# Four-layer transformer on one core: up products of the last feed-forward in fours, value pieces moved into two normalisations

## The chip, the cores and the metric

The kernel runs on 1 core of one Trainium2 chip. Its time is the device time of one execution, in microseconds. Before the change the median of 3 runs is 1510.85 us (1509.21 to 1513.04).

TensorE multiplies (PE; its weight loads are PEld), VectorE (DVE) and ScalarE (ACT) read its results from eight banks of PSUM, GpSimd (POOL) works on SBUF alone, and SyncE (SP) issues the loads and stores. The five engines run their own instruction lists in order and wait for one another by semaphores.

## The reference, cut to what matters

Eight blocks of 128 tokens with 512 features pass through four layers of attention and feed-forward, each behind a layer normalisation and added to the residual `X`. Three places matter here:

- Third feed-forward: `down(silu(x Wgate) * (x Wup))`, with 1376 hidden features in eleven tiles.
- Fourth attention: grouped heads (32 query, 8 key and value heads of 128), keys and queries rotated by position, keys and values projected from a context of 1024 rows that doesn't depend on `x`.
- Last feed-forward: the 512 features are permuted, cut into 16 heads of 32, each head goes through its own `up` (32 to 128), an exact Gelu and its own `down` (128 to 32), and the result is permuted back.

```
t = t[:, perm].reshape(b * l, h, d)
t = jnp.einsum('bhd,hdm->bhm', t, up)
t = jax.nn.gelu(t, approximate=False)
t = jnp.einsum('bhm,hmd->bhd', t, down)
```

## The kernel before, in words

Every value that TensorE multiplies is split into a high and a low part, and a product is three matmuls: high by high, high by low, low by high (`mm3`, L412, L416, L417). ScalarE makes the high part while it copies out of PSUM, DVE subtracts it to make the low part.

Weights come in units of 128x512. SP loads a unit into one of five stage slots, ScalarE makes its high part in a ring of ten slots (`hi.upto`, L1162), GpSimd its low part (`lo.upto`, L1005). A slot of the ring is free again when TensorE counts `w_used` up, which rides on a later matmul (`owed`). The constants `U_...` number the units in the order in which they are loaded.

The context's keys and values for the fourth attention are made long before, in 32 pieces of twelve matmuls (`kv_pe` on TensorE, `kv_act` on ScalarE, which copies a piece to `kvs`, and `store_kv` on SP, which stores it to DRAM). Pieces 0 to 23 lie in the second layer. Pieces 24 to 31 are the second half of the values; their four units stand behind those of the third feed-forward. Before the change 24 and 25 are made behind the third feed-forward, 26 in the middle of the fourth attention's normalisation, 27 to 31 behind it.

A normalisation (`ln_pe`, `ln_act`, `ln_dve`) goes block by block: DVE normalises a block to `xn`, TensorE transposes it in four parts (L479) into one of two banks, ScalarE copies the high part (L488), DVE makes the low part (L461). TensorE's transposes of block b wait for the low part of block b-2. The fourth attention's starts behind a mask that SP loads and DVE compares.

Behind that normalisation come five query products (`queries3`), and on DVE first the rotation of the keys (`rope_keys`, L1788 and L1790), then that of each query (`rope_queries`, L1802 and L1804); GpSimd adds the halves (L1113). The scores (L2296) start when four queries and the keys are there.

The last feed-forward works on eight tiles (four groups of 128 features by two halves of 512 tokens), numbered 0 to 7; tile o feeds the up products 4o to 4o+3, one for each 32 rows. The stations of a product n are: TensorE permutes the tile with a one-hot matrix (`permuted`, L2345 and L2346, eight matmuls); ScalarE and DVE split it (`tile_hi`, L1471, `tile_lo`, L1855); TensorE makes the up product from 32 rows (L412 to L417); ScalarE applies Gelu (L1485); DVE casts the high part `gel_h` (L1881); GpSimd subtracts for the low part `gel_l` (L1153); TensorE adds the down product (L2373 to L2375, three matmuls) to the output of tile o; behind the fourth, ScalarE and DVE split that output (`last_hi`, L1479, `last_lo`, L1875). `gel`, `gel_h` and `gel_l` have two buffers each. TensorE's list has up product n, then down product n-2; a new tile is permuted behind each of the first five up products. The tail (L2383, L2384) permutes back and DVE adds to `X`.

Of the kernel before, what the change touches and what calls it, by code (L numbers as in the profile page):

```python
# [21 lines left out]
P = 128  # L22
# [23 lines left out]
U_L2F = U_L2X + 10  # L46
U_V3B = U_L2F + 3 * len(FT)
U_L3X = U_V3B + 4
# [50 lines left out]
def lay_out(i):  # L99
# [20 lines left out]
    units += [wo[j] for j in range(4)]  # L120
    zeros = np.zeros((D, P - FT[-1]), np.float32)
# [70 lines left out]
def program(nc, d, out):  # L192

    with ExitStack() as ctx:
# [166 lines left out]
        t2h, t2l = xTh_b, xTl_b  # L361
# [300 lines left out]
        def kv_pe(t, upto):  # L662

            while next_kv[0] < upto:
                i = next_kv[0]
                next_kv[0] += 1
                u = unit_kv(i)
                if i == 0:
                    t.wait_ge(c_lo, KT)
                if i >= 2:  # L670
                    t.wait_ge(c_ev, i - 1)
                o = bank_kv(i)[:]
                if i < 16:
# [12 lines left out]
                ins.then_inc(c_pj, 1)  # L686
                if i < 16 and i % 2:
                    owed[0] += 1
                if i in (23, 31):
                    owed[0] += 4  # L690
# [71 lines left out]
        def unit_kv(i):  # L762

            if i < 16:
                return U_K3 + i // 2 + (i >= 4)
            return U_V3 if i < 24 else U_V3B
# [5 lines left out]
        def kv_act(a, upto):  # L772

            while done_kv[0] < upto:
                i = done_kv[0]
                a.wait_ge(c_pj, i + 1)
                if i >= 2:
                    a.wait_ge(*free_kv(i - 2))
                nc.scalar.activation(kvs[:, i % 2, :], bank_kv(i)[:], ACT.Copy).then_inc(c_ev, 1)
                done_kv[0] += 1  # L780
# [93 lines left out]
        def _(sp):  # L874
# [58 lines left out]
            def store_kv(i):  # L933

                sp.wait_ge(c_ev, i + 1)
                nc.sync.dma_start(raw_kv(i), kvs[:, i % 2, :]).then_inc(s_kv[i % 2], 16)
# [37 lines left out]
            for i in range(24, N_KV):  # L974
                store_kv(i)
# [26 lines left out]
        def _(g):  # L1002
# [90 lines left out]
            for gr in range(16):  # L1093
# [5 lines left out]
                if 4 <= gr < 10:  # L1099
                    lo.upto(U_L2F + gr - 3)  # L1100

            ln_pool(g, LN_L2F[0])
            lo.upto(U_V3B)
# [45 lines left out]
            for n in range(32):  # L1149
# [3 lines left out]
                nc.gpsimd.tensor_tensor(gel_l[:, n % 2, :], gel[:, n % 2, :], f32(gel_h[:, n % 2, :]), ALU.subtract).then_inc(z_gl, 1)  # L1153
# [3 lines left out]
        def _(a):  # L1157
# [223 lines left out]
            for l in range(2, N2 + 6):  # L1381
# [10 lines left out]
                if l >= 8 and l % 4 == 0:  # L1392
# [5 lines left out]
                    if 4 <= gr < 10:  # L1398
                        hi.upto(U_L2F + gr - 3)
# [9 lines left out]
            ln_act(a, LN_L2F[1], xTh_b)  # L1409
            u = U_L2F  # L1410
            hi.upto(u + RING)
            for i, group in enumerate(FGROUPS):
                for f in group:
                    for half in range(2):
# [7 lines left out]
                        if half == 0:  # L1422
                            hi.upto(min(u + RING, U_V3B))
                    u += 2
                high2(2 * group[-1] + 1, group, i)
                hi.upto(min(u + RING, U_V3B))
# [41 lines left out]
            def tile_hi(n):  # L1468
                a.wait_ge(z_t, n + 1)
                c = slice(n % 2 * HALF, (n % 2 + 1) * HALF)  # L1470
                nc.scalar.activation(tTh[:, n // 2, c], bank[n % 4][:], ACT.Copy).then_inc(z_th, 1)  # L1471
# [22 lines left out]
        def _(v):  # L1494
# [357 lines left out]
            def tile_lo(n):  # L1852
                v.wait_ge(z_th, n + 1)
                c = slice(n % 2 * HALF, (n % 2 + 1) * HALF)
                nc.vector.tensor_tensor(tTl[:, n // 2, c], bank[n % 4][:], f32(tTh[:, n // 2, c]), ALU.subtract).then_inc(z_tl, 1)  # L1855
# [21 lines left out]
            for n in range(32):  # L1877
# [3 lines left out]
                nc.vector.tensor_copy(gel_h[:, n % 2, :], gel[:, n % 2, :]).then_inc(z_gh, 1)  # L1881
                if n < 5:
                    tile_lo(n + 3)
# [9 lines left out]
        def _(t):  # L1893
# [345 lines left out]
            ln_pe(t, LN_L2F[1])  # L2239
            t.wait_ge(ln_lo, B * (LN_L2F[1] + 1))  # L2240
            u = U_L2F
            for i, group in enumerate(FGROUPS):
                for f in group:
                    for half in range(2):
                        n = 2 * f + half
                        if n >= 2:
                            t.wait_ge(g_h, n - 1)
                        for j in range(2):
# [87 lines left out]
            def permuted(n):  # L2336

                if n >= 4:
                    t.wait_ge(z_tl, n - 3)
                c = slice(n % 2 * HALF, (n % 2 + 1) * HALF)  # L2340
                for k in range(KT):
# [3 lines left out]
                    nc.tensor.matmul(bank[n % 4][:], w, xTh_b[:, k, c], start=k == 0, stop=False)  # L2345
                    ins = nc.tensor.matmul(bank[n % 4][:], w, xTl_b[:, k, c], start=False, stop=k == KT - 1)  # L2346
                ins.then_inc(z_t, 1)

            for n in range(3):
                permuted(n)  # L2350
            uh, ul = unit(U_L3F)
            for n in range(34):
                if n < 32:
                    i4, half, gr = n // 8, n // 4 % 2, slice(32 * (n % 4), 32 * (n % 4) + 32)
                    if n % 4 == 0:
                        t.wait_ge(z_tl, n // 4 + 1)
                    if n >= 2:
                        t.wait_ge(z_g, n - 1)
                    w, c = slice(i4 * P, (i4 + 1) * P), slice(half * HALF, (half + 1) * HALF)
                    mm3(bank[4 + n % 2][:], uh[gr, w], ul[gr, w], tTh[gr, i4, c], tTl[gr, i4, c], True, True).then_inc(z_up, 1)  # L2360
                    if n < 5:
                        permuted(n + 3)
                m = n - 2
                if m >= 0:
                    o = m // 4
                    if m == 0:
                        t.wait_ge(z_dn, 1)
                    if m % 4 == 0 and o >= 2:
                        t.wait_ge(z_ol, o - 1)
                    t.wait_ge(z_gl, m + 1)  # L2370
                    hh = 4 * (m // 8) + m % 4
                    dst = bank[6 + o % 2][:]
                    nc.tensor.matmul(dst, down_h[:, hh, :], gel_h[:, m % 2, :], start=m % 4 == 0, stop=False)  # L2373
                    nc.tensor.matmul(dst, down_l[:, hh, :], gel_h[:, m % 2, :], start=False, stop=False)
                    nc.tensor.matmul(dst, down_h[:, hh, :], gel_l[:, m % 2, :], start=False, stop=m % 4 == 3).then_inc(z_dp, 1)  # L2375
# [29 lines left out]
```

## Time and profile before

| What | us |
|---|---|
| median of 3 runs | 1510.85 |
| lowest and highest | 1509.21, 1513.04 |
| the profiled execution's own time | 1513.07 |
| its span, first to last instruction | 1511.1 |
| busy in it: PE, DVE, ACT, POOL | 1366.1, 966.1, 595.7, 529.4 |

The mean granted clock of TensorE over the span is 0.951 of full speed; in any one stretch it is one of two levels, 1.2 and 2.4 GHz, and a mean between them is a share of time at each. Busy time of TensorE counts overlapped matmuls, so what one costs is the distance between two starts. In timeline rows the columns are start, duration, engine, line, operation, what it writes and reads, shape, count, and in brackets the idle time of the engine just before with what ended it.

### The profile page before, as it was taken

How to read it: one execution, taken by the hardware profiler on the slowest of the kernel's cores; microseconds unless marked ns; L12 is line 12 of the kernel's file. 1: busy time of each engine (PE TensorE's matmuls, PEld its weight loads, DVE VectorE, ACT ScalarE, POOL GpSimd, SP SyncE). 2: the span in 40 equal slices, each digit the busy share in tenths (PEclk: the TensorE clock that was granted, in tenths of full speed). 3: DMA queues.
4: the chain of work that ended last, by engine and by line, in shares of the span. 5: the costliest groups of instructions: out<-in, count | busy, mean ns of one | idle time of the engine just before them, and what ended most of it. 6: DMA issues, size and time to landing. Idle time of an engine off the chain costs nothing.

```text
span 1511.1 us, 20683 instructions
## 1 busy us (share of the span) xinstructions
PE 1366.1 (90%) x6966; PEld 1020.6 (68%) x6966; DVE 966.1 (64%) x2126; ACT 595.7 (39%) x1605; POOL 529.4 (35%) x531
## 2 busy tenths in 40 slices
PE   2888877888998999989999889999999999998798
PEld 1555544666677777667877677777777787776555
DVE  6999956587432688832222666777777777776633
ACT  2777762361222345432212224444344443443331
POOL 5001003532222444132211354454454544543163
PEclk9999976998997999989999999999999999999799
DMA  5211112312121000011110231111211111100001
GB/s 163 57 43 30 33 32 91 104 63 82 44 77 49 1 15 29 1 42 43 42 42 15 91 105 35 49 36 50 64 56 49 36 49 63 57 22 1 7 1 56
DMA packets 54251, 72.76 MB, mean 48 GB/s; under 512 B 6130, under 2 KB 24818, under 8 KB 54148
## 3 DMA queue, kind: packets, MB, share of 16 engines
q1 hardware_dynamic: 53168, 70.20, 14.8%
q8 instruction: 57, 0.93, 0.2%
q10 hardware_dynamic: 980, 1.25, 0.2%
q14 instruction: 46, 0.38, 0.1%
HBM read 56.75 MB, written 10.49 MB: 44 GB/s over the span
## 4 chain that ended last, share of the span: by engine, by line
PE 65%; DVE 18%; issue 6%; POOL 5%; ACT 3%; DMA 2%; SPq 1%; POOLq 0%; DVEq 0%; ACTq 0%
PE bank L412 16%; PE bank L417 14%; PE bank L416 14%; PE bank L2318 3%; PE bank L2296 2%; PE bank L2211 2%; PE bank L2193 2%; DVE topv L1534 2%; DVE xn L1804 1%; DVE top L1528 1%; PE bank L2305 1%; PE bank L479 1%; DVE bank L1826 1%; DVE xn L1790 1%; DMA ring_l<-k 1%
## 5 line engine op out<-in xcount | busy, mean ns | idle before, releaser
L1005 POOL TENSOR_TENSOR ring_l<-stage,ring_h 128x512 fp32r<-128x512 f32 x133 | 179.0, 1364 | 236.4 <-ACT ring_h L1162 236.4
L412 PE MATMUL bank<-xTh_b,ring_h 128*128 128x512 f32 x464 | 191.0, 412 | 2.9 <-issue 1.5
L416 PE MATMUL bank<-xTl_b,ring_h 128*128 128x512 f32 x464 | 185.1, 399 | 0.0
L417 PE MATMUL bank<-xTh_b,ring_l 128*128 128x512 f32 x464 | 184.9, 399 | 0.0
L1113 POOL TENSOR_TENSOR q<-xn 128x512 f32<-128x512 f32 x64 | 82.3, 1285 | 221.0 <-DVE xn L1804 221.0
L412 PE MATMUL bank<-ring_h,o3h 128*128 128x512 f32 x256 | 125.5, 490 | 0.8 <-issue 0.8
L1444 ACT ACTIVATE probsT<-bank 128x512 f32<-128x512 f32 x64 | 38.3, 599 | 205.5 <-PE bank L2305 205.5
L1453 ACT ACTIVATE probs<-bank,nbias 128x128 f32<-128x128 f32 x256 | 90.7, 366 | 54.3 <-DVE nbias L1828 54.3
L412 PEld LDWEIGHTS bank<-xTh_b,ring_h 128*128 128x128 f32 x464 | 88.6, 191 | 23.3 <-issue 4.5
L417 PEld LDWEIGHTS bank<-xTh_b,ring_l 128*128 128x128 f32 x464 | 88.2, 190 | 21.7
L416 PEld LDWEIGHTS bank<-xTl_b,ring_h 128*128 128x128 f32 x464 | 88.7, 191 | 18.6
L417 PE MATMUL bank<-ring_h,o3l 128*128 128x512 f32 x256 | 101.0, 395 | 0.0
L416 PE MATMUL bank<-ring_l,o3h 128*128 128x512 f32 x256 | 100.1, 391 | 0.0
L1162 ACT ACTIVATE ring_h<-stage 128x512 fp32r<-128x512 f32 x133 | 79.2, 628 | 35.1 <-DMA stage<-in_units_dram 18.8
L1804 DVE TENSOR_TENSOR xn<-bank,sinT 64x512 f32<-64x512 f32 x128 | 88.1, 688 | 1.7
L1838 DVE TENSOR_TENSOR o3l<-bank,o3h 128x512 fp32r<-128x512 f32 x64 | 44.3, 691 | 61.3 <-ACT o3h L1463 61.3
L1818 DVE TENSOR_TENSOR X<-X,bank 128x512 f32<-128x512 f32 x64 | 44.0, 687 | 54.1 <-PE bank L417 53.6
L1758 DVE TENSOR_TENSOR hid<-silu,bank 128x512 f32<-128x512 f32 x22 | 15.1, 688 | 97.7 <-PE bank L417 97.7
L1138 POOL TENSOR_TENSOR probs<-probs,rsums 128x512 f32<-128x512 f32 x64 | 67.2, 1050 | 17.6 <-DVE rsums L1834 17.6
L2296 PEld LDWEIGHTS bank<-k,q 128*128 128x128 f32 x512 | 66.8, 191 | 7.7 <-issue 2.4
L2318 PE MATMUL bank<-probsT,v 128*128 128x512 f32 x128 | 66.1, 597 | 4.1 <-ACT probsT L1444 4.1
L2296 PE MATMUL bank<-k,q 128*128 128x128 f32 x512 | 67.5, 274 | 1.1 <-POOL q L1113 1.1
(323 smaller groups left out, 3324.9 us busy)
## 6 DMA issues: line engine op xcount, KB each, us to landing
stage<-in_units_dram SPq DMA_DIRECT2D x133, 256.0 KB, 3.1
ring_l<-k SPq DMA_DIRECT2D x64, 64.0 KB, 2.1
raw_k<-kvs SPq DMA_DIRECT2D x16, 256.0 KB, 2.1
raw_v<-kvs SPq DMA_DIRECT2D x16, 256.0 KB, 2.0
kraw<-raw_k SPq DMA_DIRECT2D x16, 256.0 KB, 3.4
v<-raw_v SPq DMA_DIRECT2D x16, 256.0 KB, 2.9
stage<-in_context_dram SPq DMA_DIRECT2D x8, 256.0 KB, 2.9
mask<-in_mask_row_dram SPq DMA_DIRECT2D x8, 256.0 KB, 3.1
```

The costliest lines, as they stand in the source:

```text
L412: ins = nc.tensor.matmul(out_ap, wh, mh, start=start, stop=False)
L416: nc.tensor.matmul(out_ap, wh, ml, start=False, stop=False)
L417: return nc.tensor.matmul(out_ap, wl, mh, start=False, stop=stop)
L1005: nc.gpsimd.tensor_tensor(ring_l[:, place_of(u), :], stage[:, u % STAGE, :], f32(ring_h[:, place_of(u), :]), ALU.subtract).then_inc(w_lo, 1)
L1113: nc.gpsimd.tensor_tensor(dst, xn[:, (at - 1) % 2, :], xn[:, 2 + (at - 1) % 2, :], ALU.add).then_inc(a3_ad, 1)
L1138: nc.gpsimd.tensor_tensor(pb, pb, rsums[:, n % 4, :].unsqueeze(2).to_broadcast((P, 4, P)), ALU.mult).then_inc(a3_pn, 1)
L1162: nc.scalar.activation(ring_h[:, place_of(u), :], stage[:, u % STAGE, :], ACT.Copy).then_inc(w_hi, 1)
L1453: ins = nc.scalar.activation(probs[:, n % 3, c], bank[n % 2][:, c], ACT.Exp, bias=nbias[:, n % 4, r:r + 1], scale=-1.0, accum_out=psums[:, ...
L1804: ins = nc.vector.tensor_tensor(xn[to, 2 + i % 2, :], src[fro, :], sinT[to, c], ALU.mult)
L1838: nc.vector.tensor_tensor(o3l[:, m % 2, :], bank[3 + m % 2][:], f32(o3h[:, m % 2, :]), ALU.subtract).then_inc(a3_ol, 1)
L2296: ins = nc.tensor.matmul(bank[n % 2][:, r * P:(r + 1) * P], q3[:, r, c], k3[:, c], start=True, stop=True)
L2318: nc.tensor.matmul(bank[3 + m % 2][:], v3[:, m % 8, :], probsT[:, m % 3, :], start=True, stop=True).then_inc(a3_pv, 1)
```

## The change

Units: the four value units are loaded ahead of those of the third feed-forward instead of being shared at its end; they stand a second time (`U_V3C`) behind it.

Pieces: 24 is made at the start of the third feed-forward's normalisation, 25, 26 and 27 behind the transposes of blocks 1, 3 and 5; ScalarE copies them between its high parts into two buffers left from the second attention, and SP stores them there. 28 to 31 lie in the same way in the fourth attention's normalisation. The third feed-forward's first half now waits for four blocks instead of eight.

Last feed-forward: the four up products of a tile are issued together, part by part over the four groups of 32 rows, into banks 0 to 3. The tiles are permuted into banks 4 and 5, two instead of four. `gel` has three buffers. ScalarE's and DVE's split of a later tile stands behind every fourth Gelu and cast instead of behind each of the first five. The output's split is put where the tile was.

```diff
-U_L2F = U_L2X + 10
-U_V3B = U_L2F + 3 * len(FT)
-U_L3X = U_V3B + 4
+U_V3B = U_L2X + 10
+U_L2F = U_V3B + 4
+U_V3C = U_L2F + 3 * len(FT)
+U_L3X = U_V3C + 4
...
-        t2h, t2l = xTh_b, xTl_b
+        t2h, t2l = tTh, tTl
...
+        def held_kv(i):
+            if 24 <= i < 28:
+                return kl2[i % 2]
+            return kvs[:, i % 2, :]
...
+            load.upto(U_L2F + 6)
+            for i in range(24, 28):
+                store_kv(i)
             load.upto(U_L3X)
...
-            ln_act(a, LN_L2F[1], xTh_b)
+            for q in range(4):
+                kv_act(a, 25 + q)
+                ln_act(a, LN_L2F[1], xTh_b, 2 * q + 2, 2 * q)
...
-            kv_act(a, 26)
-            ln_act(a, LN_L3X[1], xTh_b, 4)
-            kv_act(a, 27)
-            ln_act(a, LN_L3X[1], xTh_b, 8, 4)
+            for q in range(4):
+                kv_act(a, 29 + q)
+                ln_act(a, LN_L3X[1], xTh_b, 2 * q + 2, 2 * q)
             hi.upto(U_L3X + 4)
-            kv_act(a, N_KV)
...
             for n in range(32):
-                a.wait_ge(z_up, n + 1)
-                if n >= 2:
-                    a.wait_ge(z_gl, n - 1)
-                nc.scalar.activation(gel[:, n % 2, :], bank[4 + n % 2][:], ACT.Gelu).then_inc(z_g, 1)
-                if n < 5:
-                    tile_hi(n + 3)
+                a.wait_ge(z_up, n // 4 + 1)
+                if n >= 3:
+                    a.wait_ge(z_gl, n - 2)
+                nc.scalar.activation(gel[:, n % 3, :], bank[n % 4][:], ACT.Gelu).then_inc(z_g, 1)
+                if n % 4 == 3 and n // 4 + 3 < 8:
+                    tile_hi(n // 4 + 3)
...
-                if n < 5:
-                    tile_lo(n + 3)
+                if n % 4 == 3 and n // 4 + 3 < 8:
+                    tile_lo(n // 4 + 3)
...
-            ln_pe(t, LN_L2F[1])
-            t.wait_ge(ln_lo, B * (LN_L2F[1] + 1))
+            kv_pe(t, 25)
+            ln_pe(t, LN_L2F[1], lambda b: kv_pe(t, 26 + b // 2) if b in (1, 3, 5) else None)
+            t.wait_ge(c_ev, 28)
...
-            kv_pe(t, 26)
-            ln_pe(t, LN_L3X[1], lambda b: kv_pe(t, 27) if b == 3 else None)
+            kv_pe(t, 29)
+            ln_pe(t, LN_L3X[1], lambda b: kv_pe(t, 30 + b // 2) if b in (1, 3, 5) else None)
             t.wait_ge(ln_lo, B * (LN_L3X[1] + 1))
-            kv_pe(t, N_KV)
...
+            def four_up(o):
+                t.wait_ge(z_tl, o + 1)
+                if o:
+                    t.wait_ge(z_g, 4 * o)
+                w, c = slice(o // 2 * P, (o // 2 + 1) * P), slice(o % 2 * HALF, (o % 2 + 1) * HALF)
+                for part in range(3):
+                    for q in range(4):
+                        gr = slice(32 * q, 32 * q + 32)
+                        ins = nc.tensor.matmul(bank[q][:], (uh, uh, ul)[part][gr, w], (tTh, tTl, tTh)[part][gr, o // 2, c],
+                                               start=part == 0, stop=part == 2)
+                ins.then_inc(z_up, 1)
...
+            permuted(0)
+            permuted(1)
+            four_up(0)
+            permuted(2)
+            for o in range(8):
+                one_down(4 * o)
+                one_down(4 * o + 1)
+                if o + 1 < 8:
+                    four_up(o + 1)
+                one_down(4 * o + 2)
+                one_down(4 * o + 3)
+                if o + 3 < 8:
+                    permuted(o + 3)
```

## Rows read from the trace of the kernel before

**Rows 1.** The page, the chain that ended last: shares of the span by engine.
```profile
PE 65%; DVE 18%; issue 6%; POOL 5%; ACT 3%; DMA 2%; SPq 1%; POOLq 0%; DVEq 0%; ACTq 0%
```

**Rows 2.** Timeline of PE, normalisation and start of the third feed-forward.
```profile
646.03 1.11 PE L479 MATMUL bank<-ident,xn 128*128 128x128 f32 x8 [2.71 <-DVE xn L452]
...
656.97 0.76 PE L412 MATMUL bank<-xTh_b,ring_h 128*128 128x512 f32 x1 [1.46 <-issue]
...
661.35 0.40 PE L416 MATMUL bank<-xTl_b,ring_h 128*128 128x512 f32 x1
```

**Rows 3.** Timeline of PE, fourth attention from its normalisation to its first scores.
```profile
854.26 1.11 PE L479 MATMUL bank<-ident,xn 128*128 128x128 f32 x8 [0.79 <-DVE xn L452]
...
863.92 0.63 PE L479 MATMUL bank<-ident,xn 128*128 128x128 f32 x4 [0.42 <-DVE xTl_b L461]
...
881.61 0.39 PE L412 MATMUL bank<-xTh_b,ring_h 128*128 128x512 f32 x1
...
892.81 0.40 PE L412 MATMUL bank<-xTh_b,ring_h 128*128 128x512 f32 x1
...
896.60 1.13 PE L2296 MATMUL bank<-k,q 128*128 128x128 f32 x8 [0.83 <-POOL q L1113]
```

**Rows 4.** Stretches: length; busy PE, PEld, DVE, ACT, POOL; then granted clock, DMA.
```profile
866.00:870.00 4.00, 4.00 (x11) 3.15 (x12) 3.97 (x3) 1.25 (x3) 4.00 (x3) 0.57 0.00 0
...
1444.00:1451.00 7.00, 7.00 (x26) 3.84 (x24) 2.31 (x5) 2.76 (x6) 5.00 (x5) 1.00 0.00 0
```

**Rows 5.** Timeline of POOL, last feed-forward: first three and last two low halves.
```profile
1431.12 1.26 POOL L1153 TENSOR_TENSOR gel_l<-probs,gel_h 128x512 fp32r<-128x512 f32 x1 [26.77 <-DVE gel_h L1881]
1432.74 1.29 POOL L1153 TENSOR_TENSOR gel_l<-probs,gel_h 128x512 fp32r<-128x512 f32 x1 [0.36 <-DVE gel_h L1881]
1434.40 1.30 POOL L1153 TENSOR_TENSOR gel_l<-probs,gel_h 128x512 fp32r<-128x512 f32 x1 [0.36 <-DVE gel_h L1881]
...
1487.60 1.28 POOL L1153 TENSOR_TENSOR gel_l<-probs,gel_h 128x512 fp32r<-128x512 f32 x1 [0.51 <-DVE gel_h L1881]
1489.37 1.27 POOL L1153 TENSOR_TENSOR gel_l<-probs,gel_h 128x512 fp32r<-128x512 f32 x1 [0.50 <-DVE gel_h L1881]
```

**Rows 6.** Timeline of ACT, start of the third feed-forward.
```profile
657.83 2.19 ACT L1162 ACTIVATE ring_h<-stage 128x512 fp32r<-128x512 f32 x4 [1.69 <-PE bank L412]
660.04 1.28 ACT L1419 ACT_TABLE_LOAD   x1
```

**Rows 7.** Timeline of DVE, fourth attention: rotation of keys and of the fourth query.
```profile
865.82 1.79 DVE L1788 SCALAR_TENSOR_TENSOR xn<-kraw,cosT 128x512 f32<-128x512 f32 x1
...
872.72 2.38 DVE L1790 SCALAR_TENSOR_TENSOR xn<-kraw,sinT 64x512 f32<-64x512 f32 x2
...
893.01 0.69 DVE L1802 TENSOR_TENSOR xn<-bank,cosT 128x512 f32<-128x512 f32 x1 [0.70 <-PE bank L417]
893.71 1.39 DVE L1804 TENSOR_TENSOR xn<-bank,sinT 64x512 f32<-64x512 f32 x2
```

**Rows 8.** Timeline of PE, fourth attention, behind its first scores.
```profile
905.05 1.12 PE L2305 MATMUL bank<-ident,probs 128*128 128x128 f32 x4 [3.64 <-POOL probs L1138]
```

**Rows 9.** Timeline of PE, third attention: outputs of four heads in column groups.
```profile
622.16 0.64 PE L2211 MATMUL bank<-probsT,v 128*32 128x256 f32 x8
622.61 0.61 PE L2211 MATMUL bank<-probsT,one 128*32 128x256 f32 x8
```

**Rows 10.** Timeline of DVE, last feed-forward: the second and third cast.
```profile
1431.56 1.10 DVE L1881 CAST gel_h<-probs 128x512 fp32r<-128x512 f32 x1
...
1433.57 0.75 DVE L1881 CAST gel_h<-probs 128x512 fp32r<-128x512 f32 x1 [0.31 <-PE bank L2375]
```

**Rows 11.** Timeline of PE and ACT: a permutation and the copy behind it.
```profile
1423.10 0.50 PE L2345 MATMUL bank<-xTh_b,pick 128*128 128x512 f32 x1
...
1425.25 0.60 ACT L1471 ACTIVATE tTh<-bank 128x512 fp32r<-128x512 f32 x1 [0.43 <-PE bank L2346]
```

**Rows 12.** Timeline of PE: the first matmul of the output permutation.
```profile
1493.17 0.47 PE L2383 MATMUL bank<-put,xTh_b 128*128 128x512 f32 x1 [1.50 <-DVE xTl_b L1875]
```

More of the change, by code:

```diff
@@ L120, in lay_out @@
     units += [wo[j] for j in range(4)]
+    units += [wv3[1, k] for k in range(KT)]
     zeros = np.zeros((D, P - FT[-1]), np.float32)
@@ L688, in kv_pe @@
                     owed[0] += 1
-                if i in (23, 31):
+                if i in (23, 27, 31):
                     owed[0] += 4
@@ L765, in unit_kv @@
                 return U_K3 + i // 2 + (i >= 4)
[L766 removed]
+            return U_V3 if i < 24 else U_V3B if i < 28 else U_V3C
+        def held_kv(i):
+            if 24 <= i < 28:
+                return kl2[i % 2]
+            return kvs[:, i % 2, :]
         def free_kv(i):
@@ L778, in kv_act @@
                     a.wait_ge(*free_kv(i - 2))
-                nc.scalar.activation(kvs[:, i % 2, :], bank_kv(i)[:], ACT.Copy).then_inc(c_ev, 1)
+                nc.scalar.activation(held_kv(i), bank_kv(i)[:], ACT.Copy).then_inc(c_ev, 1)
                 done_kv[0] += 1
@@ L935, in store_kv @@
                 sp.wait_ge(c_ev, i + 1)
-                nc.sync.dma_start(raw_kv(i), kvs[:, i % 2, :]).then_inc(s_kv[i % 2], 16)
+                nc.sync.dma_start(raw_kv(i), held_kv(i)).then_inc(s_kv[i % 2], 16)
             context_load(0)
@@ L973, in _ @@
                 values_load(0, half)
-            for i in range(24, N_KV):
+            for i in range(28, N_KV):
                 store_kv(i)
@@ L1099, in _ @@
                 if 4 <= gr < 10:
-                    lo.upto(U_L2F + gr - 3)
+                    lo.upto(U_V3B + gr - 3)
             ln_pool(g, LN_L2F[0])
-            lo.upto(U_V3B)
+            lo.upto(U_V3C)
             lo.upto(U_L3X)
@@ L1398, in _ @@
                     if 4 <= gr < 10:
-                        hi.upto(U_L2F + gr - 3)
+                        hi.upto(U_V3B + gr - 3)
             def high2(n, group, i):
@@ L1470, in tile_hi @@
                 c = slice(n % 2 * HALF, (n % 2 + 1) * HALF)
-                nc.scalar.activation(tTh[:, n // 2, c], bank[n % 4][:], ACT.Copy).then_inc(z_th, 1)
+                nc.scalar.activation(tTh[:, n // 2, c], bank[4 + n % 2][:], ACT.Copy).then_inc(z_th, 1)
             for n in range(3):
@@ L2247, in _ @@
                             t.wait_ge(g_h, n - 1)
+                        else:
+                            t.wait_ge(ln_lo, B * LN_L2F[1] + 4 * half + 4)
                         for j in range(2):
@@ L2336, in permuted @@
             def permuted(n):
-                if n >= 4:
-                    t.wait_ge(z_tl, n - 3)
+                if n >= 2:
+                    t.wait_ge(z_tl, n - 1)
                 c = slice(n % 2 * HALF, (n % 2 + 1) * HALF)
@@ L2344, in permuted @@
                     w = pick[:, k, n // 2 * P:(n // 2 + 1) * P]
-                    nc.tensor.matmul(bank[n % 4][:], w, xTh_b[:, k, c], start=k == 0, stop=False)
-                    ins = nc.tensor.matmul(bank[n % 4][:], w, xTl_b[:, k, c], start=False, stop=k == KT - 1)
+                    nc.tensor.matmul(bank[4 + n % 2][:], w, xTh_b[:, k, c], start=k == 0, stop=False)
+                    ins = nc.tensor.matmul(bank[4 + n % 2][:], w, xTl_b[:, k, c], start=False, stop=k == KT - 1)
                 ins.then_inc(z_t, 1)
-            for n in range(3):
-                permuted(n)
@@ L2351, in _ @@
             uh, ul = unit(U_L3F)
[L2352 to L2375, printed above, removed]
@@ new lines, in one_down @@
+            def one_down(m):
+                o, hh = m // 4, 4 * (m // 8) + m % 4
+                if m == 0:
+                    t.wait_ge(z_dn, 1)
+                if m % 4 == 0 and o >= 2:
+                    t.wait_ge(z_ol, o - 1)
+                t.wait_ge(z_gl, m + 1)
+                dst = bank[6 + o % 2][:]
+                nc.tensor.matmul(dst, down_h[:, hh, :], gel_h[:, m % 2, :], start=m % 4 == 0, stop=False)
+                nc.tensor.matmul(dst, down_l[:, hh, :], gel_h[:, m % 2, :], start=False, stop=False)
+                nc.tensor.matmul(dst, down_h[:, hh, :], gel_l[:, m % 2, :], start=False, stop=m % 4 == 3).then_inc(z_dp, 1)
```

10 lines of the change are left out of this document (5 added, 5 removed).

## The prediction

> **What bounds the kernel now.** I read the chain of the page first: two thirds of the span is TensorE [rows 1], so what counts is where that chain leaves TensorE or runs it slowly. The change touches three such places. (a) The normalisation before the third feed-forward: TensorE stands 2.71 us before the first transposes, and the products behind them start at 656.97 at the half clock; the eleventh starts only at 661.35 [rows 2]. (b) The normalisation before the fourth attention: the transposes start at 854.26, the first query product at 881.61, and most of the time between is the last five value pieces; the scores start at 896.60 [rows 3]. (c) The last feed-forward: TensorE is busy for all of 7.00 us of a stretch of 7 [rows 4]; an up product and its down product take six matmuls, and GpSimd starts one low half per such pair, at 1487.60 and 1489.37, every 1.78 us [rows 5]. Six matmuls at 0.233 us (11.2 us for 48, 881.61 to 892.81 [rows 3]) are 1.40; the other 0.38 go to the two switches between 32 rows and 128 in each pair.
>
> **Part A, third feed-forward.** Added: four pieces of 12 matmuls; 48 matmuls take 881.61 to 892.81, so a piece takes 2.80 us warm [rows 3]. Piece 24 goes into the 2.71 us of idleness: +0.1. Then come four pairs of transposes at 1.11 us (the warm pair of 646.03) and three pieces between them: 4 x 1.11 + 3 x 2.80 = 12.84, so the first product starts at 646.03 + 0.1 + 12.84 = 658.97, but warm, since dense work ended just before. Before, the eleventh product came at 661.35 instead of 656.97 + 10 x 0.233 = 659.30: 2.05 us lost to the clock, as good as a warm start at 659.02. So the four pieces cost nothing; without that cover, if they left the clock low, they would cost 2. The copies (0.60 us on ScalarE) and DVE's halves run under the pieces. What is late next is ScalarE: the ring is now filled with eight units instead of four before the first silu. Four are staged (2.19 us for four [rows 6]); the others wait for SP, whose loads stand behind the four stores, and for GpSimd's low halves. I put the first silu at 669.7 (660.2 + 2.2 for the staged, about 5.5 for the rest, which follow GpSimd's low halves and a load each, 1.28 table load [rows 6], 0.60), its product with DVE at 670.5, and TensorE wants it at 658.97 + 11.2 = 670.2: +0.3, between 0 and +2.5.
>
> **Part A, fourth attention.** Piece 28 replaces 24 and 25 ahead of the first transposes; these still start at 854.26, since the mask's load sets that. TensorE now idles about 3.5 us before them. Then again 12.84 us if warm, up to 867.1; if cold, the first pair takes about 0.9 more and the first nine matmuls of piece 29 1.7 more (866 to 870 at a granted clock of 0.57, [rows 4]): 869.7. The five pieces behind the normalisation (15.6 us) are gone from there. What is late next is not TensorE: the key rotation on DVE, which ran under the pieces from 865.82 to 875.10, 9.28 us, now stands in front of the query rotations [rows 7]. It starts some 1.4 us behind the last transposes (863.92 + 0.63 to 865.82 is 1.27 for one; here two come in a row [rows 3, 7]), at 868.5 (warm) or 871.1 (cold); + 9.28, + 4 query rotations of 2.09 (893.01 to 895.10), + 1.50 to the scores (895.10 to 896.60) gives 887.7 or 890.3. TensorE's own way would be a first query at about 870 (ring units split by ScalarE and GpSimd behind the normalisation) + 15.0 (881.61 to 896.60) = 885, so DVE binds. Gain 8.9 warm, 6.3 cold. A stop of 3.64 us is followed by transposes that take 1.12 us for four, at the half clock, where the warm eight took 1.11 [rows 2, 8], so cold is likelier: -7.2. Bounds: -5, and -11.5 if the key rotation were so fast that TensorE bound.
>
> **Part B, last feed-forward.** The ups of four heads come together, 12 matmuls, part by part over four groups of 32 rows and four banks. Nothing in the trace packs rows. The nearest row packs columns: eight records of 256 columns in 0.45 us (622.16 to 622.61 [rows 9]), where 2048 columns at 0.233 us per 512 would take 0.93: 2.1 times as fast. Bounds: 3 x 0.233 = 0.70 and 12 x 0.233 = 2.80; by that row 1.35, plus 0.38 for the switches. The page "TensorE: Matmul & The Clock Gate" of the Trainium skill (Part 3, measured speedup) gives 3.07 for four row groups, an estimate of 0.91 us, by which the sum would be under 1 us less; no run here shows it. So TensorE's part falls from 32 x 1.78 to about 8 x (1.73 + 12 x 0.233) = 36 us and no longer binds.
>
> What binds instead is the order written for ScalarE and TensorE. ScalarE copies tile o+3 right behind Gelu 4o+3; TensorE permutes that tile only behind down product 4o+3, and that waits for Gelu 4o+3, DVE's cast and GpSimd's low half. So Gelu 4o+4 (and behind ScalarE, DVE's cast 4o+4) waits until the whole group is through. For o = 0 to 4 the stages are no longer overlapped. One such period, from the group's first low half to the next group's:
> GpSimd four low halves. Each is 1.28 us, but a cast issued while GpSimd runs ends only 0.28 us behind it (1431.56 + 1.10 = 1432.66 against 1432.38; 1433.57 + 0.75 = 1434.32 against 1434.03), so starts lie 1.62 and 1.66 apart [rows 5, 10]; the second cast of a group is done before, so 1.28 + 1.64 + 1.64 + 1.28 = 5.84. Then the last down product 0.75, the permutation until ScalarE's copy 2.15 (1423.10 to 1425.25), copy 0.60 and 0.03 to DVE, DVE's low half of the tile 0.69 and of the last output 0.69 (as at 893.01; the second not in the first period), cast and start 0.50 (0.51 idle before GpSimd at 1487.60) [rows 5, 7, 11]. Sum 11.25, the first 10.5. Before, four pairs took 7.1.
> The first low half moves from 1431.12 to 1432.5: the third permutation stands behind the first four ups, which wait for tile 0. So low half number 20 (from 0) starts at 1432.5 + 10.5 + 4 x 11.25 = 1488.0; the next two groups take 6.2 and 6.56 (four times 1.64), the last 6.2 to its end: 1507.0; from there to the output permutation 2.53 as before (1489.37 + 1.27 to 1493.17 [rows 5, 12]): 1509.5 against 1493.17: +16.3. The output permutation itself is unchanged.
> The clock adds to it: behind each permutation TensorE idles 3.4 to 3.9 us, about the 3.64 after which the half clock was granted [rows 8]. Then two downs and the four ups run slow, and the permutation comes 0.95 later (two more of 0.6, less what hides behind GpSimd). Bounds 0 and 5 x 0.95 = 4.7; I take four, 3.8. B = +20.1. Lower end +11.5: no wait of casts for GpSimd (8 groups x 0.6 less) and no cold clock; upper end, ups not packed: +28 and more.
>
> One rule speaks against this part beyond that. The page "SBUF — State Buffer" of the Trainium skill (who interferes with whom) says that a DVE cast and a GpSimd operation hold a shared port exclusively, the later one blocked until the earlier ends. The trace agrees for casts behind GpSimd (the 0.28 us above); no row shows a cast ahead of it. By the rule alone, a second cast that comes first would push GpSimd back by its own 0.43 us once per group, 8 x 0.4 = 3 us more than my sum.
>
> **Sum.** +0.3 - 7.2 + 20.1 = +13.2 on the profiled execution, 1513.07 (span 1511.1 and 1.97 around it), so 1526.3. That execution lies 2.2 above the median of 1510.85; for the median I say 1524.
>
> **Rivals.**
> R1, the fours run at GpSimd's pace: the tile copies are ready when ScalarE comes to them, and the groups follow each other. For it: GpSimd's and DVE's own work is all there is then. Against: the permutation stands behind down 4o+3 in TensorE's order. It decides wherever ScalarE's wait before Gelu 4o+4 is under 1 us. Then 1432.5 + 8 x 6.56 - 0.4 + 2.53 = 1487, -6; with A -6.9: 1498. Faster.
> R2, the ups aren't run together: row groups take 0.23 us each as now. Then each period has 1.45 more behind its second down, in part cold, 28 to 38 in B: 1532 to 1542. For it: only column groups are shown to overlap. Against: the same mechanism seems at work there.
> R3, the small end: casts don't wait (they are early), the clock holds through the gaps, and the fourth attention gains 8.9: +11.5 - 8.9 + 0.3 = +2.9, 1513.8: no change that can be told.
> R4, the pieces bring nothing in the fourth attention, because queries wait for ring units that ScalarE splits only after the last copy: A +0.3 to 1, B as forecast: 1531. For it: ScalarE splits at 865.08 now, after all its halves. Against: split and low half take about 2.2 us for the first unit, and DVE is later still.
>
> **How the numbers follow.** Forecast 0.60, R1 0.08, R2 0.12, R3 0.12, R4 0.08. Under 0.3% (4.5 us) either way can't be told from no change here: 1506.3 to 1515.4. Forecast's own range is 1515.5 to 1532. Range for 8 in 10: 1511 to 1535, leaving out R1, and the upper half of R2. Faster 0.08 (R1), same 0.13 (R3 and a little), slower 0.79.
>
> **What would show it.** In the profile after: ScalarE waits 3 to 5 us before its tile copy in five places and none later; low halves of GpSimd start in groups of four, 11 us apart until the sixth group, then about 6.5; TensorE idles over 3 us behind each of permutations 3 to 7. The 12 ups start within 1.4 us. At the fourth attention the scores start 6 to 9 us earlier counted from the mask's end, with key and query rotations back to back on DVE. The third feed-forward's first product is warm and some 2 us later. The prediction is wrong if the groups of low halves follow each other at 7 us or less from the start, or if the ups take 2.8 us.

## The result, and the profile after

The changed kernel takes 1527.53 us, median of 4 runs (1523.42 to 1532.69), the kernel before 1510.84 beside it: ratio 1.0111, 95% interval 1.0078 to 1.0145: slower by 1.1%. The profiled execution took 1528.26 (span 1526.5) against 1513.07 (1511.1): 15.4 us more span. It came in 3.5 us above what was forecast for the median, inside the range.

Stage by stage, each distance taken within one trace, so that a shift of the whole cancels:

| stretch | before | after | difference |
|---|---|---|---|
| start of the span to the third attention's last projection (TensorE's work there is unchanged) | 641.67 | 640.70 | -0.97 |
| from there to the fourth attention's transposes (third feed-forward) | 212.59 | 212.35 | -0.24 |
| from there to the first scores | 42.34 | 35.87 | -6.47 |
| from there to the first low half of the last feed-forward | 534.52 | 535.47 | +0.95 |
| from there to the output permutation | 62.05 | 82.79 | +20.74 |
| from there to the end of the span | 17.9 | 19.3 | +1.4 |

The loss is one stage. GpSimd's timeline there, which answers to [rows 5] (start, us busy, line, shapes, count, then the idle time before and what ended it):

```profile
1424.39 2.60 POOL L1164 TENSOR_TENSOR gel_l<-probs,gel_h 128x512 fp32r<-128x512 f32 x2 [27.82 <-DVE gel_h L1892]
1428.15 1.28 POOL L1164 TENSOR_TENSOR gel_l<-probs,gel_h 128x512 fp32r<-128x512 f32 x1 [1.15 <-DVE gel_h L1892]
1429.79 1.28 POOL L1164 TENSOR_TENSOR gel_l<-probs,gel_h 128x512 fp32r<-128x512 f32 x1 [0.36 <-DVE gel_h L1892]
1436.14 2.67 POOL L1164 TENSOR_TENSOR gel_l<-probs,gel_h 128x512 fp32r<-128x512 f32 x2 [5.08 <-DVE gel_h L1892]
...
1449.36 2.61 POOL L1164 TENSOR_TENSOR gel_l<-probs,gel_h 128x512 fp32r<-128x512 f32 x2 [6.96 <-DVE gel_h L1892]
...
1461.14 2.61 POOL L1164 TENSOR_TENSOR gel_l<-probs,gel_h 128x512 fp32r<-128x512 f32 x2 [5.59 <-DVE gel_h L1892]
...
1473.04 2.62 POOL L1164 TENSOR_TENSOR gel_l<-probs,gel_h 128x512 fp32r<-128x512 f32 x2 [5.22 <-DVE gel_h L1892]
...
1484.84 2.61 POOL L1164 TENSOR_TENSOR gel_l<-probs,gel_h 128x512 fp32r<-128x512 f32 x2 [5.77 <-DVE gel_h L1892]
...
1491.88 1.28 POOL L1164 TENSOR_TENSOR gel_l<-probs,gel_h 128x512 fp32r<-128x512 f32 x1 [0.36 <-DVE gel_h L1892]
...
1498.45 1.28 POOL L1164 TENSOR_TENSOR gel_l<-probs,gel_h 128x512 fp32r<-128x512 f32 x1 [0.36 <-DVE gel_h L1892]
```

There are eight groups of four: 11.75, 13.22, 11.78, 11.90 and 11.80 us from one group's start to the next, with 5.08 to 6.96 us of GpSimd's time lost ahead of each; then 7.04 and 6.57, when no tile is left to permute. ScalarE says what the groups wait for (timeline of ScalarE, same kernel; L1482 is the copy of a permuted tile, L1496 the Gelu):

```profile
1425.86 0.60 ACT L1496 ACTIVATE probs<-bank 128x512 f32<-128x512 f32 x1 [6.79 <-POOL gel_l L1164]
1434.41 0.60 ACT L1482 ACTIVATE tTh<-bank 128x512 fp32r<-128x512 f32 x1 [7.95 <-PE bank L2359]
1434.91 1.57 ACT L1496 ACTIVATE probs<-bank 128x512 f32<-128x512 f32 x3
```

The group's last Gelu ends at 1426.46, the copy stands behind it until 1434.41, and the three Gelus of the next group follow at once: their ups had been ready. The five waits of this kind are 7.95, 8.77, 7.38, 7.50 and 7.40 us. TensorE's side, first around the second period, then the third four and the output permutation, which answers to [rows 12]:

```profile
1433.99 0.39 PE L2359 MATMUL bank<-xTl_b,pick 128*128 128x512 f32 x1
1437.62 0.50 PE L2386 MATMUL bank<-gel_h,down_h 128*128 128x512 f32 x1 [3.25 <-POOL gel_l L1164]
...
1440.44 0.80 PE L2373 MATMUL bank<-tTh,ring_h 32*128 32x512 f32 x4
1441.03 0.64 PE L2373 MATMUL bank<-tTl,ring_h 32*128 32x512 f32 x4
1441.46 0.63 PE L2373 MATMUL bank<-tTh,ring_l 32*128 32x512 f32 x4
...
1465.49 0.60 PE L2373 MATMUL bank<-tTh,ring_h 32*128 32x512 f32 x4
1465.92 0.41 PE L2373 MATMUL bank<-tTl,ring_h 32*128 32x512 f32 x4
1466.15 0.40 PE L2373 MATMUL bank<-tTh,ring_l 32*128 32x512 f32 x4
...
1507.18 0.76 PE L2410 MATMUL bank<-put,tTh 128*128 128x512 f32 x1 [1.50 <-DVE tTl L1886]
1507.74 0.63 PE L2411 MATMUL bank<-put,tTl 128*128 128x512 f32 x1
```

Four products of four row groups take one step: 0.23 us at the full clock (1465.92 to 1466.15), 0.43 at the half (1441.03 to 1441.46). Below, cold means at the half clock and warm at the full one. Stretches of the same kernel (length; busy PE, PEld, DVE, ACT, POOL; granted clock, DMA), the fourth attention first; the second answers to the first of [rows 4]:

```profile
853.00:866.00 13.00, 12.02 (x68) 10.08 (x68) 7.70 (x15) 6.01 (x12) 0.00 (x0) 1.00 0.51 169
866.00:870.00 4.00, 2.19 (x6) 1.76 (x7) 3.97 (x5) 2.31 (x5) 3.60 (x3) 0.80 0.55 164
...
1436.00:1449.00 13.00, 9.14 (x32) 5.80 (x32) 2.65 (x7) 3.54 (x8) 5.21 (x4) 0.74 0.00 0
1449.00:1461.00 12.00, 7.69 (x32) 4.84 (x32) 3.03 (x8) 3.37 (x8) 5.17 (x4) 0.86 0.01 3
```

In these two stretches of the last feed-forward the mean granted clock is 0.74 and 0.86, against 1.00 in the stretch of the kernel before [rows 4]. In the fourth attention TensorE's way answers to [rows 3], VectorE's to [rows 7]:

```profile
853.05 1.11 PE L481 MATMUL bank<-ident,xn 128*128 128x128 f32 x8 [3.28 <-DVE xn L454]
867.81 0.47 PE L414 MATMUL bank<-xTh_b,ring_h 128*128 128x512 f32 x1 [2.75 <-POOL ring_l L1016]
877.92 0.47 PE L414 MATMUL bank<-xTh_b,ring_h 128*128 128x512 f32 x1 [2.74 <-issue]
888.92 1.13 PE L2309 MATMUL bank<-k,q 128*128 128x128 f32 x8 [0.82 <-POOL q L1124]
```

```profile
866.55 1.66 DVE L1799 SCALAR_TENSOR_TENSOR xn<-kraw,cosT 128x512 f32<-128x512 f32 x1
...
875.73 0.69 DVE L1813 TENSOR_TENSOR xn<-bank,cosT 128x512 f32<-128x512 f32 x1
...
882.54 0.69 DVE L1813 TENSOR_TENSOR xn<-bank,cosT 128x512 f32<-128x512 f32 x1 [2.59 <-PE bank L419]
```

The key rotation takes 866.55 to 875.70 and the first query rotation follows it, as forecast; but then VectorE stands 2.59 us before the third, whose product TensorE began only at 877.92. That product was also slow: its twelve matmuls took 4.42 us (877.92 to 882.34) instead of 2.80, at a granted clock of 0.66 from 878 to 880 and 0.50 from 880 to 882.

### The profile page after: what moved, and what is told of

It reads as the page before. It is cut to its first block, busy times and chain, and to the rows that moved or that the text cites. A ratio compares the mean times of both kernels' runs of the same rounds, so it can differ in the third digit from the quotient of the medians.

```text
span 1526.5 us, 20700 instructions
## 1 busy us (share of the span) xinstructions
PE 1349.1 (88%) x6966; PEld 1014.3 (66%) x6966; DVE 968.7 (63%) x2126; ACT 595.5 (39%) x1609; POOL 534.9 (35%) x535
## 4 chain that ended last, share of the span: by engine, by line
PE 63%; DVE 19%; issue 7%; POOL 5%; ACT 3%; DMA 1%; SPq 1%; POOLq 0%; DVEq 0%; ACTq 0%
PE bank L414 15%; PE bank L419 14%; PE bank L418 14%; PE bank L2331 3%; DVE topv L1545 3%; PE bank L2309 2%; PE bank L2222 2%; DVE top L1539 2%; PE bank L2204 2%; PE bank L481 1%; DVE xn L1815 1%; PE bank L2318 1%; DVE bank L1837 1%; POOL gel_l L1164 1%; DVE xn L1801 1%
## 5 line engine op out<-in xcount | busy, mean ns | idle before, releaser
L1016 POOL TENSOR_TENSOR ring_l<-stage,ring_h 128x512 fp32r<-128x512 f32 x137 | 184.1, 1363 | 231.0 <-ACT ring_h L1173 231.0
```

The source lines that it names most:

```text
L1016: nc.gpsimd.tensor_tensor(ring_l[:, place_of(u), :], stage[:, u % STAGE, :], f32(ring_h[:, place_of(u), :]), ALU.subtract).then_inc(w_lo, 1)
```

## The experiments

**The two parts alone.** The kernel before with only the hunks of the value pieces, and with only those of the last feed-forward.

> The kernel before with the value pieces' part alone (pieces 24 to 27 in the third feed-forward's normalisation, 28 to 31 in the fourth attention's); the last feed-forward is left as it was. Theory, that the two parts add up and the pieces gave 6.5 us in the fourth attention and nothing in the third feed-forward: 5.5 to 8 us less than before, about 1504, with the last feed-forward's 62.05 us from the first low half to the output permutation unchanged. Rival 1, that the pieces only shift waits and the fourth attention's gain is given back by the first scores: 0 to 2 us less. Rival 2, that TensorE's clock later in the kernel pays for it: the same time as before, with a lower granted clock behind the fourth attention.

Measured: ratio to before 0.9956 (0.9938 to 0.9974), that is -6.7 us, between -3.9 and -9.4; from the first low half to the output permutation 62.08 us (62.05 before). The theory's 5.5 to 8 us hold as far as this can be told: the interval reaches from 3.9 to 9.4, and the medians (1508.21 and 1512.68) lie 4.5 apart. Both rivals are out. In its profiled execution the fourth attention went from transposes to scores in 38.43 us, not 35.87: there the half clock was granted behind the idle time ahead of the transposes.

> The kernel before with the last feed-forward's part alone (up products in fours, tiles permuted into two banks, three Gelu buffers). Theory, that the loss is all in this stage: 20.7 us more from the first low half to the output permutation and 1.4 us more behind it, 22 us in all, about 1533. Rival, that part of the loss comes from the two parts together (the stage entered at another clock): under 17 us more.

Measured: 1.0143 (1.0127 to 1.0159), +21.6 us; the stage took 82.3 us (1431.96 to 1514.23), 20.2 more than before, and the tail behind it 19.6, 1.6 more. So the loss is all in this part, and the parts add: -6.7 + 21.6 = +14.9, where both together gave +16.8 (11.8 to 21.9).

**The wait taken away, from either side.** First TensorE's order:

```diff
             for o in range(8):
+                if o + 3 < 8:
+                    permuted(o + 3)
                 one_down(4 * o)
...
                 one_down(4 * o + 3)
-                if o + 3 < 8:
-                    permuted(o + 3)
```

> The changed kernel with one line moved: tile o+3 is permuted ahead of the first down product of group o instead of behind its last. Theory, that ScalarE's tile copy, which stands behind the group's last Gelu, waits for a permutation that TensorE does only after the group's last down product, and that the next four's Gelu waits behind that copy: the copy's wait of 7.4 to 8.8 us goes, a group takes 6.6 to 7.7 us instead of 11.8 to 13.2, from the first low half to the output permutation it is 7 x 6.6 to 7.7 + 8.7 = 55 to 63 us instead of 82.8, and the time is 20 to 28 us under the changed kernel's, 1500 to 1508. Rival 1, that a four itself is what a group waits for, because it needs four free banks and so all four Gelus before it: a group still takes 9.5 us or more, 75 us in all, 1520. Rival 2, that the cold clock makes the groups long: 11 us a group as long as the granted clock stays at 0.86 or lower.

Measured: 0.9947 (0.993 to 0.9965), 1505.81 us, under the kernel before. Low halves of GpSimd and the output permutation in that run:

```profile
1419.78 2.61 POOL L1164 TENSOR_TENSOR gel_l<-probs,gel_h 128x512 fp32r<-128x512 f32 x2 [26.90 <-DVE gel_h L1892]
...
1427.70 1.29 POOL L1164 TENSOR_TENSOR gel_l<-probs,gel_h 128x512 fp32r<-128x512 f32 x1 [1.26 <-DVE gel_h L1892]
...
1434.30 1.30 POOL L1164 TENSOR_TENSOR gel_l<-probs,gel_h 128x512 fp32r<-128x512 f32 x1 [0.36 <-DVE gel_h L1892]
...
1441.41 1.29 POOL L1164 TENSOR_TENSOR gel_l<-probs,gel_h 128x512 fp32r<-128x512 f32 x1 [0.36 <-DVE gel_h L1892]
```

```profile
1477.46 0.47 PE L2410 MATMUL bank<-put,tTh 128*128 128x512 f32 x1 [1.50 <-DVE tTl L1886]
```

Groups of 7.92, 6.60 and 7.11 us, the stage 57.68 instead of 82.79: the theory's numbers, but for the first group, which ran at a granted clock of 0.52 (1419 to 1427). Neither rival holds: no later group takes more than 7.11 us, and the cold first one takes 7.92, not 11. The granted clock is 1.00 from 1427 to 1475, though nothing was done for it: it came back with the work. But this edit also moves TensorE's own work. The second leaves TensorE's order as it is:

```diff
-                if n % 4 == 3 and n // 4 + 3 < 8:
-                    tile_hi(n // 4 + 3)
+                if n % 4 == 3 and n // 4 + 2 < 8:
+                    tile_hi(n // 4 + 2)
```

(the same for `tile_lo` on VectorE; two tiles instead of three are split ahead of the loops.)

> The changed kernel with TensorE's order left as it is and only the copies of the tiles moved: ScalarE and VectorE split tile o+2 behind the last Gelu and cast of group o, instead of tile o+3, which TensorE hasn't permuted yet. Theory, that ScalarE's wait for the tile, and not TensorE's order or its clock, makes the groups long: ScalarE's wait of 7.4 to 8.8 us goes, a group takes 6.6 to 7.7 us, the stage from the first low half to the output permutation 55 to 63 us and the time is 20 to 28 us under the changed kernel's, as with the tiles permuted earlier. Rival, that the permutation's place (behind the last down product, ahead of the next group's first) is what costs, because TensorE does it late and cold: groups of 9.5 us or more, less than 12 us gained.

> The changed kernel again, beside the run with copies later. Both theories: 1.0 to 1.4% more than the kernel before, and the same periods of 11.8 to 13.2 us in the last feed-forward.

Measured: with copies later 0.993 (0.9907 to 0.9952), 1502.18 us; the changed kernel beside it 1.0115 (1.0096 to 1.0134), 1531.53, with periods of 11.80 to 13.24 us again. The medians lie 29 us apart, a little more than the theory's 20 to 28; 24.6 of them are this stage (82.88 us in the changed kernel's second profile, 58.25 with copies later), the rest lies ahead of it. ScalarE's timeline of the run with copies later:

```profile
1433.85 0.60 ACT L1496 ACTIVATE probs<-bank 128x512 f32<-128x512 f32 x1 [0.66 <-POOL gel_l L1164]
1434.43 0.60 ACT L1482 ACTIVATE tTh<-bank 128x512 fp32r<-128x512 f32 x1
1437.38 1.09 ACT L1496 ACTIVATE probs<-bank 128x512 f32<-128x512 f32 x2 [2.35 <-PE bank L2373]
```

The copy follows its Gelu with no wait, and the next Gelus wait for the four (L2373), which is what the data ask for. The stage takes 58.25 us (1424.52 to 1482.77). So either end of the wait, moved, cures it: the wait is the cause, and the permutation's place behind the last down product costs no more by itself than the 0.6 us between 58.25 and 57.68.

**The clock alone.** Ahead of the first down product of groups 1 to 5:

```diff
+                    if 0 < o < 6:
+                        for _ in range(14):
+                            nc.tensor.matmul(dst, down_h[:, 0, :], down_h[:, 0:4, :], start=True, stop=True)
```

> The changed kernel with 14 products of 128 by 512 ahead of the first down product of groups 1 to 5, into the bank which that product then overwrites: they fill the 3.3 to 3.9 us for which TensorE idles there, and their results are not used. Theory, that the order of TensorE's work makes the groups long and the cold clock behind these idles adds a part: the granted clock of these groups goes from 0.73 to 0.86 to near 1.00, each cold stretch (a four at 0.43 instead of 0.23 us a step, half a permutation) goes, 0.5 to 1.5 us a group, 3 to 6 us in all, and ScalarE's copy still waits 6 us or more: 1521 to 1525. Rival, that the clock is the cause: 12 us or more less, under 1516.

Measured: 1.0141 (1.012 to 1.0162): no gain, a miss. Timeline of TensorE in that run, the fillers of the first two of these groups:

```profile
1428.40 3.36 PE L2388 MATMUL bank<-down_h 128*128 128x512 f32 x14
...
1441.21 5.07 PE L2388 MATMUL bank<-down_h 128*128 128x512 f32 x14 [2.01 <-DVE tTl L1886]
```

I had overlooked that from group 2 on the fillers' bank comes free only with the last output's low half: they start 2.01 us late, in part at the half clock, and push the downs back, so these groups take 14.2 us. Group 1 shows what was asked: filled from 1428.40, the granted clock 1.00 from 1430 to 1441, and it takes 11.24 us (GpSimd's starts at 1430.33 and 1441.57). ScalarE's copy still waits 6.77 us in it:

```profile
1439.23 0.60 ACT L1482 ACTIVATE tTh<-bank 128x512 fp32r<-128x512 f32 x1 [6.77 <-PE bank L2359]
```

So a full clock alone doesn't bring the groups together. At that length the five groups of the changed kernel would be 60.45 - 5 x 11.24 = 4.3 us shorter, against 24.5 (82.79 - 58.25) for the copies' place. The clock's share is an estimate from this one group.

**The packing.** The run with tiles earlier, with

```diff
-                for part in range(3):
-                    for q in range(4):
+                for q in range(4):
+                    for part in range(3):
```

> The kernel of the run with tiles earlier, with the twelve products of a four in another order: the three of one row group one behind the other, then the next group's, instead of one of each row group by turns. Theory, that products of different row groups run beside each other only where they follow each other by turns, so that a four takes 12 x 0.23 = 2.8 us instead of 3 x 0.23 = 0.7 us, and that the four is on the path from a group's last Gelu to the next group's first: 1.6 to 2.1 us for each of 7 groups, 11 to 15 us more than the run with tiles earlier, from the first low half to the output permutation about 70 us. Rival, that GpSimd's low halves cover the four: 0 to 4 us more, groups of 7.1 us as they are.

Measured: 0.9952 (0.9932 to 0.9972), no difference from tiles earlier, and for neither reason. A four of that run and the down product behind it:

```profile
1430.18 0.53 PE L2373 MATMUL bank<-tTh,ring_h 32*128 32x512 f32 x4
1430.51 0.43 PE L2373 MATMUL bank<-tTl,ring_h 32*128 32x512 f32 x4
1430.74 0.43 PE L2373 MATMUL bank<-tTh,ring_l 32*128 32x512 f32 x4
1431.11 0.50 PE L2386 MATMUL bank<-gel_h,down_h 128*128 128x512 f32 x1
```

The twelve take 0.93 us to the next product, as by turns (0.90, 1431.59 to 1432.49 in the run with tiles earlier). In the records the first parts of all four row groups begin together although the program issues three of one group first. The theory fell: row groups ran beside each other in either order. What brings the products of the four groups side by side, TensorE or a step ahead of it, the trace doesn't show. So what an unpacked four would cost was not measured.

**The casts.** The run with tiles earlier, with the high halves of the Gelus made by `nc.scalar.activation(gel_h..., ACT.Copy)` behind each Gelu instead of by VectorE's `tensor_copy`.

> The kernel of the run with tiles earlier, with the casts of the Gelu results to high halves on ScalarE instead of VectorE. Theory, that VectorE's cast can't finish while GpSimd's low half runs (it ends 0.28 us behind it, whenever it began, and GpSimd starts 0.36 us after its last one): on ScalarE it is free of that, GpSimd's starts come 1.3 to 1.5 us apart instead of 1.64, as ScalarE's 4 x (0.6 + 0.6) + 2 x 0.6 = 6.0 us a group allows, and the stage takes 50 to 55 us instead of 57.7. Rival, that the cast waits for the down product two before it, which frees its buffer: the starts stay 1.64 us apart, or get longer behind ScalarE's own queue, and the time is the same or up to 10 us more.

Measured: 0.9937 (0.992 to 0.9953), the same as tiles earlier within the intervals; the stage got longer, 61.5 us (1416.51 to 1477.97). GpSimd's timeline:

```profile
1448.36 2.55 POOL L1164 TENSOR_TENSOR gel_l<-probs,gel_h 128x512 fp32r<-128x512 f32 x2 [0.78 <-ACT gel_h L1500]
1451.95 1.27 POOL L1164 TENSOR_TENSOR gel_l<-probs,gel_h 128x512 fp32r<-128x512 f32 x1 [1.03 <-PE bank L2388]
1453.58 1.30 POOL L1164 TENSOR_TENSOR gel_l<-probs,gel_h 128x512 fp32r<-128x512 f32 x1 [0.37 <-ACT gel_h L1500]
1455.67 2.50 POOL L1164 TENSOR_TENSOR gel_l<-probs,gel_h 128x512 fp32r<-128x512 f32 x2 [0.78 <-ACT gel_h L1500]
```

The first two low halves of a group now follow each other with no gap, but the 1.63 us between the third and the fourth stay, and the third waits for a down product (as its cast does with tiles earlier, where it waits 1.71 us for one): the middle groups take 7.3 us, the first 10.30. The rival is nearer: buffers and ScalarE's queue set this pace too. What VectorE's and GpSimd's meeting costs by itself stays open.

**The bank in the fourth attention.** The run with tiles earlier, with

```diff
+        bank_q = lambda p: bank[(6, 7, 5, 4)[p] if p < 4 else 6 + p % 2][:]
...
-                if p >= 2:
-                    t.wait_ge(a3_rp, rope_q(p - 2))
+                if p >= 4:
+                    t.wait_ge(a3_rp, rope_q(p - (4 if p < 6 else 2)))
```

> The kernel of the run with tiles earlier, with the first four query products of the fourth attention in four PSUM banks (6, 7, 5, 4) instead of two, so that the third doesn't wait for the rotation of the first. Theory, that VectorE is the bound there after the pieces moved (key rotation 9.1 us, then four query rotations) and that its 2.59 us of idle time ahead of the third query's rotation come from that bank: from the last layer norm's transposes to the first scores 33.3 us instead of 35.9, 2 to 3 us less in all. Rival, that weight units or GpSimd's sums are as late: 0 to 1 us less.

Measured: 0.9926 (0.9912 to 0.9941), 1500.65 us, the lowest median of all versions, under both kernels. VectorE's query rotations and TensorE's first scores there:

```profile
879.48 0.69 DVE L1814 TENSOR_TENSOR xn<-bank,cosT 128x512 f32<-128x512 f32 x1
...
881.61 0.69 DVE L1814 TENSOR_TENSOR xn<-bank,cosT 128x512 f32<-128x512 f32 x1
```

```profile
887.31 0.91 PE L2310 MATMUL bank<-k,q 128*128 128x128 f32 x6 [3.66 <-POOL q L1125]
```

The rotations follow each other every 2.13 us with no idle time, and VectorE's start on the keys to the scores falls from 22.36 us (865.11 to 887.47 with tiles earlier) to 19.16 (868.15 to 887.31): 3.2 us, as the theory has it. From the transposes it is 34.25 instead of 33.3, because this execution was at the half clock there for a while. The end-to-end gain on tiles earlier, 0.2%, can't be told from none: the two intervals overlap.

## Why the prediction was right

- **Part B, what binds.** Right: ScalarE's copy of tile o+3 behind Gelu 4o+3 waits for a permutation behind down 4o+3, and the groups fall apart. Shown by taking the wait away from either side. Forecast for the five periods 10.5 + 4 x 11.25 + 3.8 for the clock = 59.3 us, measured 60.45. I wrote that ScalarE would wait 3 to 5 us; it is 7.95 and 8.77: I had counted TensorE's idle time alone; the wait also covers the group's last two low halves, its down products and the permutation.
- **The first low half's delay.** Forecast +1.4, measured +0.95 from the scores on.
- **The two groups behind.** Forecast 6.2 and 6.56, measured 7.04 and 6.57. The first of them still begins cold: its third low half starts 3.75 us behind its first (1484.84 to 1488.59) instead of 2.92, because the third cast waits 2.99 us for the first down product, in a stretch at a granted clock of 0.68.
- **The cold clock.** Forecast 3.8 in the periods, 4.3 by the filled group. Missed: the output permutation, "unchanged" in my words, now starts at the half clock ([rows 12] has 0.47 us for its first product, now 0.76) and the tail is 1.4 us longer. B is +23.1 (0.95 + 20.74 + 1.4) instead of +20.1.
- **The size of a four.** I took 1.35 us plus 0.38 for the switches; three steps of 0.23 make 0.70, my lower bound, and 0.90 to 0.93 pass up to the next product in the warm runs above. By the Trainium skill's page "TensorE: Matmul & The Clock Gate" (Part 3, measured speedup) the estimate was 0.91 without switches; in the runs the three steps take 0.70, and 0.90 to 0.93 with the switches. In a group whose four ran at the full clock from its second step on (1465.92) it hid behind a low half: the group's last down product still waits 0.41 us for GpSimd, at 1467.88. So the error cost nothing there.
- **Part A, third feed-forward.** Forecast +0.3, measured -0.24. The first product comes at 656.94, no later than before [rows 2], and at the full clock, where I had 658.97. TensorE's start had moved 0.97 ahead, and the four pairs of transposes take 0.79 to 0.89 us from start to start: my 1.11 is a duration, which counts the overlap with the next matmul, and made the normalisation 1 us too long (11.87 us from the first transposes to the first product, forecast 12.84). TensorE then waits 0.8 us for the first silu's product, where I had 0.3.
- **Part A, fourth attention.** Forecast -7.2, measured -6.47, but not by my way. In this execution the clock stayed full through transposes and pieces (the warm case, -8.9), the key rotation started 0.7 us sooner than my chain had it and took 9.15 instead of 9.28, and 2.59 and 0.70 us were lost ahead of the third and fourth rotations, where my chain had none. The third query's product needs the bank that the first query's rotation frees, and that rotation now stands behind the keys'; the product then ran in part at the half clock, which is 1.6 of the 2.59. The run with four banks shows it: there TensorE goes through all five query products without a stop and at the full clock (869.41 to 883.25). That -6.47 lies near the -7.2 that I chose between warm and cold is luck: the clock was guessed wrong and the bank missed. In the second profile of the same kernel the half clock came (0.76 from 853 to 866) and this stretch took 39.30 us, a gain of only 3.0, outside my bound of -5.
- **R1** came out in the runs with the wait removed: groups of 6.6 to 7.1 us after the first, so its condition was the right one. **R2** fell with the trace: four row groups share a step. **R3** fell: casts waited, the clock didn't hold in the last feed-forward, the attention gained 6.5. **R4** fell: the scores came 6.5 us earlier.
- **The total.** The span grew by 15.4 instead of 13.2: part B +3.0 above the forecast (tail 1.4, five periods 1.2, the cold sixth group 0.8, first low half -0.5), the fourth attention +0.7, the third feed-forward -0.5, and -0.97 from the stretch ahead, which I hadn't forecast. The errors partly cancel.
- **The casts and GpSimd.** A cast issued while a low half runs does end only behind it: in the run with tiles earlier one took 1.29 us, beside one of 0.43 that met none (timeline of VectorE; GpSimd's low half ran from 1452.30 to 1453.58, and the cast ended at 1453.86):

```profile
1451.79 0.43 DVE L1892 CAST gel_h<-probs 128x512 fp32r<-128x512 f32 x1 [1.71 <-PE bank L2388]
1452.57 1.29 DVE L1892 CAST gel_h<-probs 128x512 fp32r<-128x512 f32 x1 [0.35 <-PE bank L2388]
```

The other direction, for which my estimate by the rule of the Trainium skill's page "SBUF — State Buffer" (who interferes with whom) was 3 us more, didn't come: in the changed kernel a group's two first casts end at 1461.40, GpSimd starts at 1461.14, before the second has ended, and its pair takes 2.61 us, 0.05 more than 2 x 1.28. (Spans on GpSimd are rough.) VectorE's two casts there:

```profile
1460.65 0.75 DVE L1892 CAST gel_h<-probs 128x512 fp32r<-128x512 f32 x2
```

Where the page and this row differ, I go by the row.

## What to carry to other kernels

Packing work into a bigger unit changes where each engine's queue may stand still: follow each engine's order of instructions through one round, and look for an instruction that waits for the end of the round while the next round's first work is queued behind it on the same engine. A result that isn't needed for two more groups may be fetched one group later; here that alone took 24.6 us from one stage. When work is taken out from under a stage, ask what it was hiding: the pieces had covered the key rotation, and behind it a bank.

## What the runs showed of the hardware

- Products on four groups of 32 rows into four banks share one step, 0.23 us for four of 512 columns at the full clock, and do so whether the program issues them by turns or group by group.
- The same idle time doesn't always bring the half clock. Ahead of the fourth attention's transposes, 3.28 us in the changed kernel and 3.44 with tiles earlier were followed by a granted clock of 1.00 (853 to 866 and 846 to 866); 3.43 us in the changed kernel's second profile and 3.44 with four banks by 0.76 (853 to 866) and 0.91 (846 to 866). Ahead of the output permutation TensorE idled 1.50 us in every version: full speed followed in the kernel before [rows 12] and with the casts on ScalarE, steps of 0.43 us a product in the changed kernel (from 1507.74) and with tiles earlier, although the granted clock had been 1.00 from 1427 to 1475 there. What decides isn't shown.
